# A stacked 128-row selection product for the first scan, and 128 rows for the spread of B in the second

### Which function is being tuned?

```python
x = layernorm(x + L0_attn(x))   # scan: 256 channels x 16 states
x = layernorm(x + L0_ffn(x))    # 32 experts, top 8, and a shared one
x = layernorm(x + L1_attn(x))   # convolution, scan: 512 channels x 16 states
x = layernorm(x + L1_ffn(x))    # 8 heads, 16 experts, top 2

# L0_attn
A_bar = exp(A * Delta)                       # (t, d, n)
B_bar = 1 / A * (A_bar - 1) * Bm             # Bm = x @ W_B.T + b_B
state = state * A_bar + x[..., None] * B_bar
y = einsum('bdn,bn->bd', state, c)           # c = x @ W_C.T + b_C

# L1_attn
h = exp(dt * A) * h + (dt * u)[:, :, None] * B_t[:, None, :]
y_t = einsum('bdn,bn->bd', h, C_t)
```

### What was edited?

The first layer's `replicate` becomes one product over all 128 rows. The tile `xa` now holds, for each pair of 32-channel groups, the high part of 64 channels on rows 0 to 63 and the low part of the same 64 on rows 64 to 127. For that x is read again from HBM, twice per half chunk, into a staging tile `raw_x`, and the low part is made on 64 partitions in place of 128, with twice the elements each. The selection matrix has eight blocks in place of four. The ring of scanned states `h` has 4 slots in place of 8. In the second layer the rows 0 to 63 of `b_parts` and `sel_b` are set to zero once, and `spread_b` uses all 128 rows in place of the upper 64.

```diff
@@ -118,7 +118,7 @@
     E1 = wb["experts"].shape[0]
     D, NE, K = 2 * P, E1 - 1, 8
     GU = 2 * D
-    REP, AB, HR, HC, RING = 2, 4, 8, 8, 3
+    REP, AB, HR, HC, RING = 2, 4, 4, 8, 3
     OFF, LAG = 23, 2
     F32R = mybir.dt.float32r
     PARTS = ((0, 0), (0, 1), (1, 0))
@@ -151,8 +151,10 @@
         step_bias = sb("step_bias", [P, 1])
         a_cols = sb("a_cols", [P, NT])
         inv_a = sb("inv_a", [P, NT])
-        xa = [sb(f"xa_{n}", [P, 2, CH], F32R) for n in ("high", "low")]
-        sel_rep = sb("sel_rep", [P, KPQ, P], F32R)
+        SEL = 2 * KPQ
+        raw_x = sb("raw_x", [P, 2, CH])
+        xa = sb("xa", [P, 4, CH], F32R)
+        sel_rep = sb("sel_rep", [P, SEL, P], F32R)
         b_rep = sb("b_rep", [P, 2, CH])
         c_rep = sb("c_rep", [P, 2, CH])
         step = sb("step", [P, 2, CH])
@@ -279,6 +282,14 @@
 
         @block.sync
         def _(sp):
+            def load_x(c, m):
+                if positive(c * 2 + m):
+                    sp.wait_ge(xa_low, c * 2 + m)
+                x = wa["x"].rearrange("(m h p) t -> m p h t", h=2, p=P // 2)[m, :, :, cols(c)]
+                for half in range(2):
+                    sp.dma_start(raw_x[half * P // 2:(half + 1) * P // 2], x).then_inc(x_loaded, 16)
+
+            load_x(0, 0)
             sp.dma_start(sel_in, wa["sel_rep"]).then_inc(loaded, 16)
             sp.dma_start(w_bc[:], wa["w_bc"].rearrange("(h p) c m -> p h c m", p=P)).then_inc(loaded, 16)
             sp.dma_start(bias[:, 0:1], wa["b_b"]).then_inc(loaded, 16)
@@ -318,6 +329,8 @@
                 for n in range(STEPS):
                     if n == Q_STORE and has(i, "back"):
                         store_weights(i, s)
+                    if n in Q_LOAD_X and has(i, "proj0"):
+                        load_x(i + 1, Q_LOAD_X.index(n))
                     g = expert_at(i, n)
                     if valid(g + 4) and positive(g + 2):
                         load_gu(g + 4, (n + 4 - OFF) % E1)
@@ -332,6 +345,7 @@
             for e in range(RING):
                 load_gu(e, e)
                 load_dn(e, e)
+            load_x(0, 1)
             over_chunks(sp, NCH, lambda c, s, first, last: iteration(c, s))
             iteration(NCH, 0)
             iteration(NCH + 1, 1)
@@ -355,10 +369,8 @@
                 if n % TPB == 0:
                     pe.wait_ge(xa_low, c * 2 + m + 1)
                 pe.wait_ge(h_ready, c * NT + n + 1 + AB - REP)
-                q = slice(QUAD * j, QUAD * j + QUAD)
-                nc.tensor.matmul(rep_ps[n % REP][:], sel_rep[q, kk, :], xa[0][q, m, :], start=True, stop=False)
-                nc.tensor.matmul(rep_ps[n % REP][:], sel_rep[q, kk, :], xa[1][q, m, :], start=False,
-                                 stop=True).then_inc(rep_ready, 1)
+                nc.tensor.matmul(rep_ps[n % REP][:], sel_rep[:, j % 2 * KPQ + kk, :], xa[:, 2 * m + j // 2, :],
+                                 start=True, stop=True).then_inc(rep_ready, 1)
 
             def add_states(c, n):
                 m, kk, j = n // TPB, n % TPB // NQ, n % NQ
@@ -529,11 +541,10 @@
                 nc.scalar.activation(e_abs[:], e_abs[:], ACT.Ln, bias=1.0).then_inc(soft, 1)
 
             def high_a(c, m):
-                if is_int(c, 2) and m == 0:
-                    act.wait_ge(k["rest_loaded"], 16)
+                act.wait_ge(x_loaded, (c * 2 + m + 1) * 32)
                 if positive(c):
                     act.wait_ge(rep_ready, (c - 1) * NT + TPB * (m + 1))
-                nc.scalar.copy(xa[0][:, m], xT[:, m, cols(c)]).then_inc(xa_high, 1)
+                nc.scalar.copy(xa[:, 2 * m:2 * m + 2, :], raw_x[:]).then_inc(xa_high, 1)
 
             def split_gu(i, n, g):
                 slot = (n - OFF) % RING
@@ -670,9 +681,12 @@
                 nc.gpsimd.tensor_tensor(step[:, s, :], step[:, s, :], e_abs[:], ALU.add).then_inc(step_part, 1)
 
             def low_a(c, m):
+
                 pool.wait_ge(xa_high, c * 2 + m + 1)
-                nc.gpsimd.tensor_tensor(xa[1][:, m], xT[:, m, cols(c)], xa[0][:, m].bitcast(F32), ALU.subtract
+                rows, of = slice(P // 2, P), slice(2 * m, 2 * m + 2)
+                nc.gpsimd.tensor_tensor(xa[rows, of, :], raw_x[rows], xa[rows, of, :].bitcast(F32), ALU.subtract
                                         ).then_inc(xa_low, 1)
+                pool.wait_ge(xa_low, c * 2 + m + 1)
 
             def weigh_state(c, s, n):
                 pool.wait_ge(h_ready, c * NT + n + 1 + AB)
@@ -703,21 +717,23 @@
                     g = expert_at(i, n)
                     if n >= 1 and below(i, NCH):
                         weigh_state(i, s, n - 1)
+                    if n == 2 and below(i, NCH):
+                        pool.wait_ge(hc_ready, i * NT + n + HR)
+                        low_a(i, 1)
+                    if n == Q_SPREAD[0] + 2 and has(i, "proj0"):
+                        pool.wait_ge(hc_ready, i * NT + n + HR)
+                        low_a(i + 1, 0)
                     if valid(g - 1):
                         split_inner((n - 1 - OFF) % E1, g - 1)
                     if valid(g + 2):
                         split_gu(n + 2, g + 2)
                     if valid(g):
                         split_dn(n, g)
-                    if n == 2 and below(i, NCH):
-                        low_a(i, 1)
                     if n == Q_LOGITS + 1 and has(i, "logits"):
                         pool.wait_ge(xb_high, i)
                         nc.gpsimd.tensor_tensor(xb[1][:, 1 - s], xT[:, :, cols(i - 1)],
                                                 xb[0][:, 1 - s].bitcast(F32), ALU.subtract).then_inc(xb_low, 1)
                     if has(i, "proj0"):
-                        if n == Q_SPREAD[0] + 2:
-                            low_a(i + 1, 0)
                         if n == Q_SPREAD[2] + 2:
                             find_error(i + 1)
                         if n == Q_SPREAD[2] + 3:
@@ -1031,7 +1047,7 @@
 
         block = ctx.enter_context(nc.Block())
         LOADS = ScanWeights.LOADS
-        CONSTS = 5
+        CONSTS = 7
 
         def is_int(c, *values):
             return isinstance(c, int) and c in values
@@ -1170,7 +1186,7 @@
                     pe.wait_ge(b_low, c + 1)
                 if not (is_int(c, 0) and q < BR):
                     pe.wait_ge(v_ready, c * NT + (q - BR + 1) * PAIR)
-                nc.tensor.matmul(b_ps[q % BR][:], sel_b[RANK:, q % N_STATE, :], b_parts[RANK:, s, :],
+                nc.tensor.matmul(b_ps[q % BR][:], sel_b[:, q % N_STATE, :], b_parts[:, s, :],
                                  start=True, stop=True).then_inc(b_ready, 1)
 
             def add_states(c, q):
@@ -1560,6 +1576,8 @@
                     done = nc.vector.tensor_scalar(conv_diag[:, m, j, :], k["ident"], conv_w[:, m, j:j + 1], None,
                                                    ALU.mult)
             done.then_inc(const_ready, 1)
+            nc.vector.memset(b_parts[0:RANK].bitcast(F32), 0.0).then_inc(const_ready, 1)
+            nc.vector.memset(sel_b[0:RANK].bitcast(F32), 0.0).then_inc(const_ready, 1)
             for rows in (slice(RANK, BLO), slice(BLO, P)):
                 one = k["ident"][rows, rows.start:rows.start + N_STATE]
                 nc.vector.tensor_copy(sel_b[rows], one.unsqueeze(2).broadcast_to([BLO - RANK, N_STATE, P])
@@ -2115,10 +2133,12 @@
         return a.reshape(-1, P).T
 
     row = np.arange(P)
-    sel_rep = np.zeros((P, KPQ, P), np.float32)
+    sel_rep = np.zeros((P, 2 * KPQ, P), np.float32)
     sel_sum = np.zeros((P, KPQ, QUAD), np.float32)
     for kk in range(KPQ):
-        sel_rep[:, kk, :] = (row[:, None] % QUAD) == (row[None, :] // N_STATE + DPT * kk)
+        for j in range(2):
+            sel_rep[:, j * KPQ + kk, :] = ((row[:, None] % (2 * QUAD))
+                                           == (row[None, :] // N_STATE + DPT * kk + QUAD * j))
         sel_sum[:, kk, :] = (row[:, None] // N_STATE + DPT * kk) == np.arange(QUAD)[None, :]
 
     sel_parts = np.zeros((P, NQ, 2, P), np.float32)
```

More of the change, by code:

```diff
@@ L130, in layer0 @@
     Q_PROJ, Q_SPREAD = (16, 20, 22), (17, 21, 23)
-    Q_RES0 = 19
+    Q_RES0, Q_LOAD_X = 19, (12, 26)
     Q_RES_B, Q_MEAN_B, Q_CENTRE_B, Q_SQUARE_B, Q_VAR_B, Q_LOG, Q_SCALE_B = OFF + 1, OFF + 3, OFF + 4, OFF + 5, OFF + 6, OFF + 7, OFF + 8
@@ L162, in layer0 @@
         h = sb("h", [P, HR, CH])
-        sel_in = h[:, 0:KPQ * P // CH].rearrange("p a b -> p (a b)").rearrange("p (k m) -> p k m", k=KPQ)
+        sel_in = h[:, 0:SEL * P // CH].rearrange("p a b -> p (a b)").rearrange("p (k m) -> p k m", k=SEL)
         carry = sb("carry", [P, NT])
@@ L190, in layer0 @@
         const_ready = sem("const_ready")
+        x_loaded = sem("x_loaded")
         xa_high = sem("xa_high")
@@ L2093, in _ @@
                         sp.wait_ge(loaded, 4 * 16)
-                layer0(nc, xT, k, {n[2:]: a for n, a in d.items() if n.startswith("a_")},
+                layer0(nc, xT, k, {"x": d["xT"], **{n[2:]: a for n, a in d.items() if n.startswith("a_")}},
```

### What did one profiled run look like?

How to read it: one execution, slowest core, us unless ns; L and a number is a source line. 1 busy time by engine, 2 the same in 40 slices (tenths; PEclk the granted TensorE clock), 3 DMA queues, 4 the chain that set the end, 5 groups by cost and what they waited for, 6 DMA issues and landing times. The chain is left out here.

```text
span 3570.4 us, 44059 instructions
## 1 busy us (share of the span) xinstructions
PE 3283.9 (92%) x11760; PEld 1685.9 (47%) x11760; DVE 2616.4 (73%) x3781; ACT 2279.6 (64%) x3239; POOL 2336.4 (65%) x1680
## 2 busy tenths in 40 slices
PE   4799999999999999998789999999987699999998
PEld 1256666666666666776333333333332233333332
DVE  6978788787878787554599999999997444444443
ACT  2356666666666666665565666567553388878887
POOL 3578787778787787775477887787784144434443
PEclk7589999999999999999899999999999699999999
DMA  1034344434343344554122222222221122222222
GB/s 71 0 99 113 107 116 112 113 112 116 108 119 112 111 114 113 145 148 117 45 70 67 66 69 66 67 69 63 71 70 39 64 99 98 105 105 98 101 102 86
DMA packets 195046, 327.07 MB, mean 92 GB/s; under 512 B 20867, under 2 KB 56868, under 8 KB 194412
## 3 DMA queue, kind: packets, MB, share of 16 engines
q1 hardware_dynamic: 194796, 324.21, 29.9%
HBM read 317.04 MB, written 7.09 MB: 91 GB/s over the span
## 5 line engine op out<-in xcount | busy, mean ns | idle before, releaser
L1431 POOL TENSOR_TENSOR c_hc<-c_h,c_c_rep 128x1024 f32<-128x1024 f32 x256 | 603.5, 2363 | 240.5 <-DVE c_h L1482 205.4
L1910 POOL TENSOR_TENSOR d_acc<-d_acc,d_prod 128x512 f32<-128x512 f32 x240 | 317.3, 1322 | 483.3 <-DVE d_prod L1978 483.0
L1482 DVE TENSOR_TENSOR_SCAN c_h<-c_decay,c_carry,c_v_ps 128x512 f32<-128x512 f32 x512 | 628.4, 1262 | 0.0
L1870 ACT ACTIVATE d_hmid<-d_up,d_b 128x1024 f32<-128x1024 f32 x512 | 540.5, 1111 | 85.5 <-PE d_up L1771 85.0
L1332 ACT ACTIVATE c_decay<-c_dt,c_a_cols 128x512 f32<-128x512 f32 x512 | 357.2, 718 | 368.8 <-DVE c_h L1482 351.3
L1182 PE MATMUL c_y_ps<-c_hc,ident 128*128 128x512 f32 x1024 | 529.4, 641 | 45.8 <-POOL c_hc L1431 38.4
L698 POOL TENSOR_TENSOR ab_inner_low<-ab_inner,ab_inner_high 128x512 fp32r<-128x512 f32 x264 | 341.7, 1294 | 296.7 <-ACT ab_inner_high L567 296.5
L556 ACT ACTIVATE ab_gate_ps<-ab_gate_ps,ab_raw_d 128x512 f32<-128x512 f32 x264 | 174.3, 660 | 513.0 <-PE ab_gate_ps L407 513.0
L774 DVE SCALAR_TENSOR_TENSOR ab_tanh<-ab_tanh,ab_gate_ps 128x512 f32<-128x512 f32 x264 | 180.8, 685 | 350.0 <-ACT ab_tanh L561 348.7
L1978 DVE SCALAR_TENSOR_TENSOR d_prod<-d_eo,d_b,d_w_rep 128x512 f32<-128x512 f32 x240 | 180.2, 751 | 322.1 <-PE d_eo L1781 239.4
L680 POOL TENSOR_TENSOR ab_hc<-ab_h,ab_c_rep 128x512 f32<-128x512 f32 x256 | 329.2, 1286 | 104.8 <-DVE ab_h L759 104.8
(11 more groups left out here) (239 smaller groups left out, 6599.7 us busy)
## 6 DMA issues: line engine op xcount, KB each, us to landing
ab_raw_gu<-in_b_experts SPq DMA_DIRECT2D x264, 256.0 KB, 3.4
ab_w_rep<-ab_w_scratch SPq DMA_DIRECT2D x264, 256.0 KB, 3.7
c_c_rep<-c_c_scratch SPq DMA_DIRECT2D x256, 256.0 KB, 3.1
d_w_rep<-d_w_scratch SPq DMA_DIRECT2D x256, 256.0 KB
ab_raw_d<-in_b_experts SPq DMA_DIRECT2D x264, 129.0 KB, 2.1
out<-xT SPq DMA_DIRECT2D x8, 512.0 KB, 2.9
xT<-in_xT SPq DMA_DIRECT2D x1, 3072.0 KB, 11.8
d_w_scratch<-d_w_t SPq DMA_DIRECT2D x8, 256.0 KB, 3.6
```

The lines of the kernel that those rows point to most:

```text
L1431: nc.gpsimd.tensor_tensor(hc[:, q % HC], h[:, q % HR], c_rep[:, q % BC].unsqueeze(1).broadcast_to([P, PAIR, CH]), ALU.mult).then_inc(hc_re ...
L1482: nc.vector.tensor_tensor_scan(out=h[:, q % HR, m, :], data0=decay[:, i % DEC, :], data1=v_ps[m][:], initial=carry[:, i:i + 1], op0=ALU.mu ...
L1870: nc.scalar.activation(hmid[:, (2 * q + r) % HM], up_ps[r][:], ACT.Gelu, bias=b1[:, e:e + 1]).then_inc(gelu_ready, 1)
L1910: nc.gpsimd.tensor_tensor(acc[:, s, g, :], acc[:, s, g, :], prod[:, q % PR, :], ALU.add).then_inc(add_ready, 1)
```

### How fast was the old version?

| | us |
|---|---|
| median of 3 | 3568.38 |
| the profiled execution's own time | 3572.29 |
| its span | 3570.4 |
| TensorE busy | 3283.9 (92%) |
| VectorE busy | 2616.4 (73%) |
| GpSimd busy | 2336.4 (65%) |
| ScalarE busy | 2279.6 (64%) |

### What happened to the run time?

Run time went down by 1.8%.

Over four executions each the median went from 3569.68 us to 3506.41 us (3503.56 to 3512.58). The ratio is 0.9823, with a 95% interval of 0.9805 to 0.9842: 63 us less. The profiled execution took 3503.56 us, with a span of 3501.7 us against 3570.4.

What follows compares the result with a forecast made beforehand. Bounds: TensorE in the first layer's steady stretch, VectorE in the second layer's scan. 3568 us less 65 (first layer), less 20 (second layer), plus 2 gave about 3485 us, 8 times in 10 between 3450 and 3520.

Steps and rivals of the forecast that it cites:

- TensorE is the nearest bound in the first layer's steady stretch, VectorE in the second layer's scan: Busy times before the change: TensorE 244.68 of 250 us in the first layer, VectorE 484.74 of 500 in the second.
- A tile gives back 0.52 us of TensorE time: First layer: one full-row product shortens the 0.99 us from last gate to first up product to about 0.46.
- 60 to 70 us of the 104 on offer arrive in the first layer: First layer: some 201 tiles beside an expert offer 104 us; 60 to 70 expected, as products wait in light steps.
- The shorter ring and the longer splits take a few us: First layer: GpSimd's two longer splits per chunk and the shorter ring for h take back a few us.
- the strongest way to a slower kernel: First layer: GpSimd's stretches cost 0.6 us a step, 120 us against 104 saved; about 3585 us; slower 0.03.
- 20 us arrive in the second layer: Second layer's scan: 128-row spread returns 20 us of VectorE's 28.6 us wait for that product.
- The larger first loads cost 2 us: Kernel start: bigger loads take back a little; the sum adds 2 us.

### Why was the prediction right, and which of its terms were off?

The main cause of the outcome is that narrow products no longer sit among full-row ones on TensorE. Take the first layer's light steps, those in which nothing but one scan tile and one expert is done and TensorE sets the pace. Such a step fell from 4.96 to 4.36 us; with the full-row product issued twice, so that the count of products is that of the kernel before, it took 4.57 us. 0.39 of the 0.60 us are thus the rows, and 0.21 the product saved. In the second layer's scan the weight load of the product that spreads B followed its neighbour by 0.94 us with 64 rows and by 0.43 us with 128, and with that part of the change alone the kernel took 3535.5 us against 3572.1.

- **TensorE is the nearest bound in the first layer's steady stretch, VectorE in the second layer's scan: right.** The second held more strictly than the first: VectorE went from 484.74 to 498.04 us busy in 500.
- **A tile gives back 0.52 us of TensorE time: right for the gap between the gate and up products, 0.99 to 0.47 us.** A light step gained a little more, 0.60 us: behind the narrow pair the second up product, too, had come 0.1 us late.
- **60 to 70 us of the 104 on offer arrive in the first layer: mis-sized.** The stretch with scan and experts side by side became 39.3 us shorter in the trace, and with the second layer's part undone the kernel took 3536.4 us against 3572.1, 36 us less. The failed part is where I looked for the loss. I expected light steps to fall short, since VectorE and GpSimd are close behind TensorE by their mean shares. The light steps that TensorE paces gained in full, and only twelve of 33 steps of the loop gained at all (0.40 to 0.65 us). Seventeen did not move, most of them steps with other work, and four got 0.07 to 0.24 us longer right behind one that had gained. In one of the seventeen ScalarE loads its function table twice, 1.28 us each, ahead of the expert's tanh (7.01 us before and after); in others VectorE has the routing, a residual or a layer norm to do, and with one of VectorE's instructions left out of each scan tile (the one that makes the driving term) three of them fell by 0.4 us to the same length with and without the change. In a step of this kind TensorE waits for a scan, and a shorter product only lengthens that wait. With that instruction out the whole gain over 207 steps rose from 39.3 to 57.2 us.
- **The shorter ring and the longer splits take a few us: not seen for the ring.** With the ring of states alone cut from eight to four the kernel before took 3572.8 us against 3572.1. The splits were not tried alone. What I had named as the strongest way to a slower kernel, GpSimd's longer stretches stopping scan, split and down product by 0.6 us in every step, did not come about: no step got more than 0.24 us longer.
- **20 us arrive in the second layer: mis-sized the other way.** The wait I named was 28.6 us and I took off a third without a row for it. The stretch became 31.0 us shorter. Of VectorE's 29.8 us of idle time in it 24.4 came back, and its busy time by the records fell by another 6.6, as neighbouring instructions overlap again where a wait is gone.
- **The larger first loads cost 2 us: small, and cancelled.** Between the two traces the first scan starts 5.0 us later, and the scan-only stretch behind it, which I had counted at nothing, is 5.8 us shorter. In the other traces the first scan starts at 36.1 to 39.0 us without these loads and at 40.1 to 41.0 with them, so part of the 5.0 is scatter.

The mechanism was right, and the size of neither main term was: the first was 26 us too large, the second 11 us too small. They partly cancel, so that 3485 was 21 us too low and the wide range held the time; that much is luck. What stays open is the cause of each single step without gain: three are shown to be VectorE's, one is read from the trace as ScalarE's table loads, and of the others only that TensorE's product does not matter in them.

### What carries over to other kernels?

When a product with few rows stands among full-row ones, fill its rows: with zeros, or better with a second operand that would have been a product of its own. Compare a loop step by step before you multiply a saving by the number of steps: a mean busy share hides that one third of the steps are paced by an engine and the rest are not. In a stretch where another engine is 97% busy, the idle time of that engine is about what a faster product can return: here VectorE had 29.8 us of it, and 31 us came back of the 102 that TensorE gave up.

### What did the runs show of the hardware?

- **Narrow products among full-row ones cost more than a product.** At the 2.4 GHz level (granted clock 1.00), full-row products of 512 columns start 0.227 us apart; a pair of 32-row products between them needed 0.99 us from the last gate product to the first up product, and a pair of full-row ones 0.70. Of the 0.39 us that a light step loses to the pair of 32-row products, 0.29 lie between these two starts; the second up product then starts 0.33 to 0.35 us behind the first in place of 0.23. The loss is about 0.1 us in each of four starts, the one between the two 32-row products included, and no run has narrow products among their like, so what the change costs and what the narrow product costs by itself are not separated. The Trainium skill, "TensorEngine Tiling (Array Packing)", Key Properties, says that a change of tiling mode drains TensorE. The trace agrees in so far as the weight load at each change comes after an idle time of about 0.36 us in the first layer and 0.76 us at the 64-row product of the second, where the load of an equal neighbour has 0.04 and 0.24.
- **A logarithm and the exponential behind it took a table load each.** The Trainium skill, "ScalarE: Activation LUTs", Table sets: the hidden batching unit, counts one load for a logarithm followed by an exponential, as one set has both. In this kernel there are two, at 683.70 and 685.67 us of the kernel after, one ahead of each. The measurement decides: 2.56 us of ScalarE time ahead of the tanh of a step whose 7.01 us the change did not shorten.
- **Half the ring of states costs nothing that can be measured in the kernel before,** ratio 1.0002 (0.9993 to 1.0012), though GpSimd is 79% busy in the steady stretch.
